# Some of the products with C of a fused two-layer scan go from VectorE to GpSimd

### What does this kernel compute?

```python
dA = exp(delta * A)                       # per channel and state
state = state * dA + (delta * u) * B_t    # a recurrence along the 512 positions
y_t = sum over the 16 states of state * C_t
y = (y + D * u) * silu(z)
```

### Which lines change?

In layer 0's groups the products with C of states 1, 4 and 9, and in layer 1's those of states 1, 3, 5 and 9, are made by GpSimd. For these states the scan writes its result to the SBUF buffer of the ring and not back to PSUM, and GpSimd, two steps later and behind that step's du B, multiplies this buffer with C in place. VectorE's scan of such a state waits until the ring's buffer is free, a wait that stood at the product one step later. ScalarE's exponential may overwrite the PSUM bank of such a state as soon as its scan is done. TensorE adds such a product three steps after its state, not one. The rest of the diff takes out a form with paired sums that was switched off, renames `PAIRS` to `FOUR` and counts the two kinds of products apart.

```diff
+            Y_AT = 1
+            POOL_STATES = ((1, 4, 9), (1, 3, 5, 9))
+
+            def by_pool(s):
+                return s % NS in POOL_STATES[across(s // NS)]
+
+            def pool_products(n):
+                return sum(by_pool(s) for s in range(n))
+
+            def dve_products(n):
+                return n - pool_products(n)
...
                 i = s % NS
-                return i % 4 if paired(s // NS) else i % 3 if i < NS - 1 else 1
...
+            def when(g, i):
+
+                return max(i + (3 if by_pool(g * NS + i) else 1), when(g, i - 1) if i else Y_AT + 2)
...
+                    if by_pool(g * NS + i):
...
                     else:
-                        pe.wait_ge(hC_done, g * NS + u[0] + 1)
+                        pe.wait_ge(hC_done, dve_products(g * NS + i + 1))
...
-                    at_least(act, hC_done, s - 3)
+                    if s >= 4 and by_pool(s - 4):
+                        act.wait_ge(scan_done, s - 3)
+                    elif s >= 4:
+                        act.wait_ge(hC_done, dve_products(s - 3))
...
+                    if i >= 2 and by_pool(s - 2):
+                        if g % NJ == 0 and (i - 2) // 4 not in {a // 4 for a in range(i - 2) if by_pool(g * NS + a)}:
+                            pool.wait_ge(C_in[(i - 2) // 4], (vb + 1) * 16)
+                        pool.wait_ge(scan_done, s - 1)
+                        h = hC[ring(s - 2)]
+                        nc.gpsimd.tensor_tensor(h, h, Cb[:, i - 2, :], ALU.mult).then_inc(pC_done, 1)
...
-                if g % NJ == 0 and i % 4 == 0:
+                if by_pool(s):
+                    return
...
+                hC_free(dve, s)
+                nc.vector.tensor_tensor(hC[ring(s)], H[i % 4][:, :], Cb[:, i, :], ALU.mult).then_inc(hC_done, 1)
+
+            def hC_free(dve, s):
                 was = next((s - d for d in range(1, min(s, NS) + 1) if ring(s - d) == ring(s)), None)
                 if was is not None:
-                    v, u = unit(was)
-                    if len(u) == 2 and was % NS == u[1]:
-                        dve.wait_ge(pool_added, pairs0[was // NS] + pairs[was // NS].index(u) + 1)
-                    else:
-                        dve.wait_ge(sum_done, sums0[was // NS] + v + 1)
-                if s == side.PAIRS * NS + 3:
+                    dve.wait_ge(sum_done, was + 1)
+                if s == side.FOUR * NS + 3:
                     side.past(dve, "vtr_done", B * NJ)
-                nc.vector.tensor_tensor(hC[ring(s)], H[i % 4][:, :], Cb[:, i, :], ALU.mult).then_inc(hC_done, 1)
 
...
-                    nc.vector.tensor_tensor_scan(H[i % 4][:, :], H[i % 4][:, :], dBu[i % 2], 0.0,
+                    if by_pool(s):
+                        hC_free(dve, s)
+                    nc.vector.tensor_tensor_scan(hC[ring(s)] if by_pool(s) else H[i % 4][:, :], H[i % 4][:, :], dBu[i % 2], 0.0,
                                                  ALU.mult, ALU.add).then_inc(scan_done, 1)
...
-            PAIRS = 5 * NJ
+            FOUR = 5 * NJ
```

More of the change, by code:

```diff
@@ L402, in scan_stage @@
             dA_done, dBu_done, scan_done, hC_done = sem("s_dA_done"), sem("s_dBu_done"), sem("s_scan_done"), sem("s_hC_done")
-            sum_done, y_done, picked, pool_added, sq_done = (sem("s_" + a) for a in ("sum_done", "y_done", "picked", "pair_added", "square_done"))
+            sum_done, y_done, picked, pC_done, sq_done = (sem("s_" + a) for a in ("sum_done", "y_done", "picked", "pC_done", "square_done"))
             dt1_in, u1_in, zeroed = sem("s_dt1_in"), [sem(f"s_u1_in{b}") for b in range(B)], sem("s_zeroed")
-            PAIRED = False
             ud_done = sem("s_ud_done")
@@ L410, in scan_stage @@
             side.y_done = y_done
-            def paired(g):
-                return g >= side.PAIRS
             def across(g):
                 return g >= GROUPS // 2
[L420 to L426, removed]
+            Y_AT = 1
[6 more added lines that the diff above has]
+                return n - pool_products(n)
             def ring(s):
                 i = s % NS
-                return i % 4 if paired(s // NS) else i % 3 if i < NS - 1 else 1
[L433 to L442, removed]
+                return i % 4 if s // NS >= side.FOUR else i % 3 if i < NS - 1 else 1
+            def when(g, i):
+                return max(i + (3 if by_pool(g * NS + i) else 1), when(g, i - 1) if i else Y_AT + 2)
             def steps():
@@ L475, in loads @@
                         sp.wait_ge(dBu_done, g * NS + i + 1)
-                        sp.wait_ge(hC_done, g * NS + i + 1)
+                        sp.wait_ge(hC_done, dve_products(g * NS + i + 1))
+                        at_least(sp, pC_done, pool_products(g * NS + i + 1))
                         if vb < B - 1:
@@ L512, in turned, with add_up @@
                     return ins
-                def add_up(g, v):
-                    u = units[g][v]
-                    if v == 0:
+                def add_up(g, i):
+                    if i == 0:
                         at_least(pe, y_done, g)
@@ L521, in add_up @@
                             turned(Y[:, g % (B * NJ), :], True, False)
-                    if len(u) == 2:
-                        pe.wait_ge(pool_added, pairs0[g] + pairs[g].index(u) + 1)
+                    if by_pool(g * NS + i):
+                        pe.wait_ge(pC_done, pool_products(g * NS + i + 1))
                     else:
-                        pe.wait_ge(hC_done, g * NS + u[0] + 1)
+                        pe.wait_ge(hC_done, dve_products(g * NS + i + 1))
                     if across(g):
-                        turned(hC[ring(g * NS + u[0])], False, v == len(units[g]) - 1).then_inc(sum_done, 1)
+                        turned(hC[ring(g * NS + i)], False, i == NS - 1).then_inc(sum_done, 1)
                     else:
-                        nc.tensor.matmul(YS[:, :], ident[:, :], hC[ring(g * NS + u[0])], start=v == 0,
-                                         stop=v == len(units[g]) - 1).then_inc(sum_done, 1)
+                        nc.tensor.matmul(YS[:, :], ident[:, :], hC[ring(g * NS + i)], start=i == 0,
+                                         stop=i == NS - 1).then_inc(sum_done, 1)
                 def first_step(pe):
@@ L538, in tensor @@
                 for g, i, vb, n in steps():
[L539 to L543, removed]
+                    if g and i == 0:
+                        add_up(g - 1, NS - 1)
+                    if i == Y_AT + 1 and g < GROUPS - 1:
                         at_least(pe, y_done, g)
@@ L546, in tensor @@
                         dt_proj(g + 1)
[L547 to L550, removed]
+                    for a in range(NS):
+                        if when(g, a) == i:
+                            add_up(g, a)
                     side.step("pe", pe, vb, n)
-                for v in range(len(units[-1])):
-                    if when(GROUPS - 1, v) >= NS:
-                        add_up(GROUPS - 1, v)
+                add_up(GROUPS - 1, NS - 1)
                 side.after("pe", pe)
@@ L593, in scalar @@
                         nc.scalar.activation(y, y, ACT.Copy, scale=dsk[1][:, g % NJ:g % NJ + 1]).then_inc(ud_done, 1)
-                    if y_at[g] + 3 <= i <= y_at[g] + 6 and g < GROUPS - 1:
-                        prep(g + 1, i - y_at[g] - 3)
+                    if Y_AT + 3 <= i <= Y_AT + 6 and g < GROUPS - 1:
+                        prep(g + 1, i - Y_AT - 3)
                     if g == 1 and i == 0:
@@ L639, in gpsimd @@
                             pool_du(pool, g + 1)
-                    if (i - 3, i - 2) in pairs[g]:
-                        pool.wait_ge(hC_done, s - 1)
-                        nc.gpsimd.tensor_tensor(hC[ring(s - 3)], hC[ring(s - 3)], hC[ring(s - 2)], ALU.add).then_inc(pool_added, 1)
+                    if i >= 2 and by_pool(s - 2):
[4 more added lines that the diff above has]
+                        nc.gpsimd.tensor_tensor(h, h, Cb[:, i - 2, :], ALU.mult).then_inc(pC_done, 1)
                     side.step("pool", pool, vb, n)
@@ L650, in dve_hC @@
                 g, i = divmod(s, NS)
-                if g % NJ == 0 and i % 4 == 0:
+                if by_pool(s):
+                    return
+                if g % NJ == 0 and i // 4 not in {a // 4 for a in range(i) if not by_pool(g * NS + a)}:
                     dve.wait_ge(C_in[i // 4], (g // NJ + 1) * 16)
                 dve.wait_ge(scan_done, s + 1)
+                hC_free(dve, s)
+                nc.vector.tensor_tensor(hC[ring(s)], H[i % 4][:, :], Cb[:, i, :], ALU.mult).then_inc(hC_done, 1)
+            def hC_free(dve, s):
                 was = next((s - d for d in range(1, min(s, NS) + 1) if ring(s - d) == ring(s)), None)
                 if was is not None:
-                    v, u = unit(was)
-                    if len(u) == 2 and was % NS == u[1]:
-                        dve.wait_ge(pool_added, pairs0[was // NS] + pairs[was // NS].index(u) + 1)
-                    else:
```

(9 more changed lines are left out.)

### What did one profiled run look like?

One profiled execution on the slowest core, in us unless ns is written; L12 is line 12 of the kernel. 1 busy time (PEld: TensorE's weight loads), 2 busy tenths in 40 slices (PEclk: granted clock), 3 DMA queues, 4 the chain that ended last, 5 costly groups with the idle time before them and its releaser, 6 DMA issues. The chain is left out here.

```text
span 2218.0 us, 20008 instructions
## 1 busy us (share of the span) xinstructions
PE 1891.8 (85%) x5807; PEld 941.3 (42%) x5807; DVE 1382.2 (62%) x1893; ACT 859.7 (39%) x1388; POOL 993.6 (45%) x879
## 2 busy tenths in 40 slices
PE   8846778779688676799999963999999999999997
PEld 2212233334233443455555532555455555555553
DVE  6799998899889886798889887564211111011100
ACT  5746554546465445456565641110011111111111
POOL 0057766676667647566666664110741110111111
PEclk9978799899899689899999965899999999999998
DMA  5099300301302104767868705212656665666554
GB/s 195 29 307 198 152 10 10 152 14 47 127 39 101 70 24 171 286 238 269 326 230 331 274 29 197 74 57 87 235 163 175 182 177 172 171 188 177 175 155 150
DMA packets 102630, 341.71 MB, mean 154 GB/s; under 512 B 16944, under 2 KB 17968, under 8 KB 84480
## 3 DMA queue, kind: packets, MB, share of 16 engines
q1 hardware_dynamic: 89008, 312.09, 41.1%
q0 software_dynamic: 13520, 28.40, 5.8%
HBM read 276.53 MB, written 65.74 MB: 154 GB/s over the span
## 5 line engine op out<-in xcount | busy, mean ns | idle before, releaser
L630 POOL TENSOR_TENSOR work<-work,big 128x512 f32<-128x512 f32 x512 | 652.6, 1278 | 336.4 <-DVE bank L686 335.1
L686 DVE TENSOR_TENSOR_SCAN bank<-bank,work 128x512 f32<-128x512 f32 x512 | 624.5, 1220 | 92.4 <-ACT bank L588 63.6
L588 ACT ACTIVATE bank<-work,An 128x512 f32<-128x512 f32 x512 | 347.4, 690 | 297.0 <-DVE work L663 295.4
L529 PE MATMUL bank<-work,ident 128*128 128x512 f32 x512 | 302.7, 696 | 136.4 <-DVE work L663 111.0
L663 DVE TENSOR_TENSOR work<-bank,big 128x512 f32<-128x512 f32 x512 | 343.7, 671 | 4.4 <-PE bank L529 3.4
L1783 PE MATMUL bank<-Y,big 128*128 128x512 f32 x528 | 257.9, 592 | 0.0
L510 PE MATMUL bank<-ident,work 128*128 128x128 f32 x1024 | 177.1, 308 | 87.9 <-DVE work L663 87.8
L1621 POOL DMA_INDIRECT out_rows<-Y,meta x39 | 61.3, 1572 | 376.1 <-ACT Y L1293 260.2
L1316 DVE SCALAR_TENSOR_TENSOR work<-work,bank 128x352 f32<-128x352 f32 (+1 forms) x62 | 35.9, 579 | 307.2 <-ACT work L1306 307.2
L529 PEld LDWEIGHTS bank<-work,ident 128*128 128x128 f32 x512 | 93.8, 212 | 309.4 <-DVE work L663 233.1
L510 PEld LDWEIGHTS bank<-ident,work 128*128 128x128 f32 x1024 | 135.1, 157 | 190.6 <-DVE work L663 146.2
(11 more groups left out here) (256 smaller groups left out, 2405.1 us busy)
## 6 DMA issues: line engine op xcount, KB each, us to landing
big<-bc_d SPq DMA_DIRECT2D x64, 1024.0 KB, 6.7
work<-gate SPq DMA_DIRECT2D x39, 704.0 KB, 4.3
work<-up SPq DMA_DIRECT2D x39, 704.0 KB, 4.1
W<-gate SPq DMA_DIRECT2D x23, 1024.0 KB, 4.9
W<-up SPq DMA_DIRECT2D x23, 1024.0 KB, 4.9
W<-down SPq DMA_DIRECT2D x23, 1024.0 KB, 5.3
work<-down SPq DMA_DIRECT2D x39, 512.0 KB, 3.8
work<-xs_d SPq DMA_DIRECT2D x62, 256.0 KB, 4.9
```

The costliest lines, as they stand in the source:

```text
L529: nc.tensor.matmul(YS[:, :], ident[:, :], hC[ring(g * NS + u[0])], start=v == 0, stop=v == len(units[g]) - 1).then_inc(sum_done, 1)
L588: nc.scalar.activation(H[i % 4][:, :], delta[g % 2], ACT.Exp, scale=An[vb // B][:, g % NJ, i:i + 1]).then_inc(dA_done, 1)
L630: nc.gpsimd.tensor_tensor(dBu[i % 2], du[g % 2], Bb[:, i, :], ALU.mult).then_inc(dBu_done, 1)
L686: nc.vector.tensor_tensor_scan(H[i % 4][:, :], H[i % 4][:, :], dBu[i % 2], 0.0, ALU.mult, ALU.add).then_inc(scan_done, 1)
```

### How fast was the old version?

| what | value |
|---|---|
| profiled execution, its own time | 2219.78 us |
| span of its trace | 2218.0 us |
| PE (TensorE) busy in the span | 1891.8 us, 85% |
| DVE (VectorE) busy | 1382.2 us, 62% |
| ACT (ScalarE) busy | 859.7 us, 39% |
| POOL (GpSimd) busy | 993.6 us, 45% |
| L630, product du B on POOL | 512 of 1278 ns |
| L686, scan on DVE | 512 of 1220 ns |
| L663, product with C on DVE | 512 of 671 ns |
| granted TensorE clock, mean | 0.922 of full |

### Faster or slower?

Run time went up by 1.7%.

The changed kernel takes 2251.53 us (median of three, 2250.55 to 2257.44) against 2219.22 us: ratio 1.0167, 95% interval 1.0147 to 1.0188. It is slower by 32 us. The span of its profiled execution is 2248.6 us, 30.6 us longer than before.

A forecast was written before the change was run, and what follows sets the result against it. VectorE was taken to bound layer 0, and TensorE's idle share to limit the gain from group 20. Gains of 0 to 5 us up to group 19 and 8 us after gave about 10 us off: 2209 us, range 2185 to 2236.

The forecast's parts named there:

- VectorE bounds layer 0: Layer 0: VectorE sets the pace, idle only some 28 us in 400; the change frees 2.0 us a group.
- A scan costs the same wherever it writes: VectorE's scans in both layers: each keeps its 1.22 us whether it writes to SBUF or PSUM.
- State 1 shares a buffer with state 15 of the group before: Three-buffer groups up to 19: state 1's scan waits for TensorE's sum, losing some 1.9 us a group, 36 us.
- The step that failed: Groups up to 19: only state 1's new wait was counted, 36 us lost against 43 us saved.
- 0 to 5 us of gain: Groups up to 19: 43 us saved, less 36 us of waiting and GpSimd's delays, leaves 0 to 5 us.
- GpSimd's delays: With two du B buffers, each extra GpSimd product delays the next scan by 0.1 to 0.2 us.
- From group 20: Four buffers, no such wait; TensorE's idle share limits the gain to 8 us of the 32 us freed.
- The way to end slower: TensorE waits at late GpSimd products, holding up woven work, while state 1's wait costs its full 36 us: about 2235 us.

### Why was the prediction wrong?

The prediction was 2209 us, in a range of 2185 to 2236; the kernel took 2251.53.

The main cause of the measured outcome: the scans that write to SBUF must wait for their ring buffer. This wait stood at a later instruction of VectorE's stream and now comes 1.9 us earlier for state 1 and 3.1 us earlier for state 4, ahead of sums that TensorE had not yet made. It left VectorE idle for 138.4 us ahead of those 112 scans, 70 us of it waiting for TensorE's sums in layer 0, against 75 us of products taken off. With that early wait alone, and every product left on VectorE, the kernel took 2281.74 us (ratio 1.0298); with the same number of products on GpSimd but of states whose buffers are free in time (0, 2 and 8 in layer 0; 0, 2, 7 and 9 in layer 1), 2190.06 us (ratio 0.9879).

Point by point:

- VectorE bounds layer 0, and 32 us of products leave it there: the relief came, but it can't be counted in full. VectorE's busy time from 137 us to its reading of the sum of group 15, the last of layer 0, fell from 542.4 to 510.6 us. With states 0, 2 and 8 on GpSimd, where no SBUF scan of these groups waits for TensorE, layer 0 got only 8.2 us (with the other states in layer 1 too) or 11.1 us shorter (with layer 1's as in the changed kernel).
- A scan costs the same wherever it writes: right, 1217 ns to SBUF, 1221 to PSUM.
- State 1 shares a buffer with state 15 of the group before and waits for its sum, which was put at a loss of 1.9 us a group: the mechanism is right, the size too high. The wait was 26.7 us in layer 0, and the 6.2 us that the reading of the sum had waited were gone, a loss of 20.5 us or 1.4 a group. With state 0 in place of 1 on GpSimd layer 0 was 18 us shorter.
- The step that failed: that the scan of state 1 is the only one up to group 19 that has to wait for a sum. State 4 takes the buffer of state 1, and in groups 16 to 19 state 3 that of state 0; the prediction names neither and puts them at nothing. The scan of state 4 waited 42.3 us in layer 0, in 13 of its 16 groups, and that of state 3 12.2 us in groups 16 to 19. In group 3 GpSimd's product of state 1 was done at 252.24 and the scan of state 4 began at 257.76; in between lay the delta projection of the next group, ScalarE's reads of it and the first sums, all through one PSUM bank. With the early wait alone and no product on GpSimd the way from the reading of the sum to that scan took 7.48 us, against 7.60 in the changed kernel, and state 4's scans waited 27.0 us; with state 0 in place of 1 on GpSimd they waited 23.4 us.
- With it, groups 0 to 19 lost 44.3 us where 0 to 5 us of gain were forecast: 32.7 in layer 0 and 11.6 in groups 16 to 19.
- GpSimd's delays at 0.1 to 0.2 us a product: a little low. From 137 us to the end of layer 0 VectorE's scans stood idle 31.4 us for du B, not 20.5: 10.9 us for 48 products, 0.23 each. With states 0, 2 and 8, as many products, it was 28.0 us, 0.16 each.
- From group 20 the gain is a part of TensorE's idle share, 8 us: somewhat low, 12.8 us of the 32 us taken off VectorE.
- The way to end slower was put at TensorE's waits for GpSimd's products, with 2235 us. The direction was seen, but the time was 16 us too low and the mechanism was another: in layer 0 TensorE stood 13.2 us for these products, and 29.7 us in the kernel with other states in both layers, which was faster than the kernel before.

Sum: -32.7 - 11.6 + 12.8 + 0.8 (the stage behind the scan) = -30.7 us, the span's difference of 30.6 us but for rounding.

Even without the waits the change can't bring 75 us. With states 0, 2 and 8 on GpSimd layer 0 got 8.2 us shorter for 32 us of products: from 165 us on, the reading of the sum waits 15.1 us for TensorE where it waited 6.2, the products 7.2 where they waited 3.4, and the SBUF scans 11.5 us, mostly for ScalarE and issue. TensorE and the shared bank are close behind VectorE.

### What carries over to other kernels?

An instruction that is given a new destination in a shared ring takes over the wait for that buffer: write down whose buffer it takes, when that one is released in the releasing engine's own stream, and how far the wait has moved ahead. Here it was 1.9 and 3.1 us, and cost mostly 1.3 to 4.6 us where it bit. Which items are handed to a helper engine can then be worth more than how many: other states in the first layer were worth 39 us and in the second 22 us more by the medians, with no operation added or taken away. Where an engine then waits for the same sum, a product taken off it is won as waiting only: of the 42.3 us at state 4 an estimated 9 us are the products of state 1 that VectorE no longer made. Follow a release back to its start, for the buffer's release looked like GpSimd's business and hung mostly on a PSUM bank that two uses share.

### What did the runs show of the hardware?

A product on VectorE with both inputs in SBUF got slower beside GpSimd, and GpSimd with it. In a kernel with the early wait alone, where VectorE makes all products and those of the 112 SBUF scans in place, all of VectorE by line, and three rows of the timeline (start, duration):

```profile
L655 DVE TENSOR_TENSOR work<-bank,big 128x512 f32<-128x512 f32 x400 | 267.8, 670 | 0.0
...
L655 DVE TENSOR_TENSOR work<-work,big 128x512 f32<-128x512 f32 x112 | 85.6, 765 | 0.0
```

```profile
512.21 1.27 POOL L974 TENSOR_TENSOR work<-work,Y 128x512 f32<-128x512 f32 x1
512.53 1.49 DVE L655 TENSOR_TENSOR work<-work,big 128x512 f32<-128x512 f32 x1
513.43 1.72 POOL L623 TENSOR_TENSOR work<-work,big 128x512 f32<-128x512 f32 x1
```

With one input in PSUM the product takes 670 ns in the mean; in place in SBUF it takes 765 ns in the mean, and 1.49 us where it begins while GpSimd is in a product of its own (L974) that reads SBUF. GpSimd's next product, a du B (L623) that begins while VectorE's is still running, takes 1.72 us and not 1.27. Not every one pays: from group 20 on the in-place product took 672 ns in the mean, while du B took 1360 ns there, against 1273 in the same stretch of the kernel before. The Trainium skill, page "SBUF — State Buffer", section "Who interferes with whom", says that a VectorE instruction with two SBUF inputs contends with a GpSimd instruction that reads SBUF, and one with at most one does not. These rows agree, and so does the scan: with one input in PSUM it kept its 1217 ns beside a GpSimd that had 143 us more to do.

A product with C takes GpSimd 1280 ns and VectorE 670, 1.9 times as long. The page "GPSIMD Engine Reference", section "4.1 Engine selection", of the Trainium skill puts two-input elementwise work at about twice VectorE's time; the trace agrees.

TensorE made some of the sums in question at its lower clock, but the change did not bring that. The rows are windows (stretch; length; busy us of PE, PEld, DVE, ACT and POOL; granted clock; DMA share; GB/s). In the changed kernel, the sums that follow the wait for the bank in group 3, a busier stretch, and all of layer 0:

```profile
253.00:259.00 6.00, 5.05 (x6) 1.83 (x6) 1.98 (x4) 4.44 (x8) 1.69 (x2) 0.55 0.00 0
400.00:600.00 200.00, 158.81 (x400) 67.56 (x398) 164.77 (x201) 102.48 (x152) 150.57 (x125) 0.95 0.20 79
165.00:763.70 598.70, 453.43 (x1048) 181.78 (x1048) 489.50 (x588) 304.03 (x448) 456.89 (x377) 0.91 0.25 82
```

In the kernel before, the stretch with the same sums of group 3, the same busier stretch, and all of layer 0:

```profile
240.00:248.00 8.00, 6.92 (x12) 2.80 (x12) 7.01 (x9) 7.95 (x13) 5.10 (x5) 0.71 0.37 128
400.00:600.00 200.00, 159.48 (x389) 66.85 (x388) 179.55 (x222) 101.79 (x151) 132.71 (x113) 0.91 0.21 79
165.00:731.00 566.00, 447.79 (x1047) 180.98 (x1046) 518.02 (x631) 303.58 (x448) 393.53 (x330) 0.91 0.27 86
```

The first stretch has a granted clock of 0.55, the lower level (1.2 GHz) for most of it, after 2.65 and 1.40 us in which TensorE stood; its six matmuls took 5.05 us, 0.84 each, and the sum for which the scan of state 4 waits is among them. In the second the clock is 0.95, and two such matmuls take 1.02 us at 520.62. Before the change the stretch with these sums had 0.71, also after 1.24 and 1.40 us of standing, and over layer 0 the clock is 0.91 in both kernels. The lower clock lengthens the chain, but it does not tell the two kernels apart.
